# Two residual additions of a tile row moved from VectorE to accumulating DMA copies issued by GpSimd

## The diff under test

For the tiles from the third on (t >= 2) two additions of 128x1024 elements leave VectorE. Instead of adding the mixed rows into x, VectorE signals that they are mixed, and GpSimd issues a copy from SBUF to SBUF that adds them into x. Instead of loading the old rows into a buffer and adding them, GpSimd issues a copy from DRAM that adds them into x once VectorE has normalised the tile. ScalarE's squares wait for the first copy. VectorE's statistics wait for the second one, and stand behind the division of their step instead of right behind the normalisation.

```diff
 def square_scalar(act, b, r, group, t):
     f = group * NB + t
-    act.wait_ge(r.added.sem, added_at(r, f))
+    if summed_by_dma(group, t):
+        act.wait_ge(r.added_dma[t % 2].sem, r.added_dma[t % 2].at(t // 2 - 1))
+    else:
+        act.wait_ge(r.added.sem, added_at(r, f))
...
-    if t > 0:
+    if t > 0 and not summed_by_dma(group, t):
         v.wait_ge(r.mixed.sem, r.mixed.at(f))
         v.tensor_tensor(tile_of(b, t), tile_of(b, t), flat(back[:, 0, :, :]), ALU.add).then_inc(r.added.sem, 1)
...
+def wait_closed(eng, r, t):
+    if summed_by_dma(1, t):
+        eng.wait_ge(r.x_dma[t % 2].sem, r.x_dma[t % 2].at(t // 2 - 1))
+    else:
+        eng.wait_ge(r.x.sem, r.x.at(t))
+
+
+def summed_by_dma(group, t):
+
+    return group == 1 and t >= 2
...
     def old_rows(t):
         if t >= CLOSE_BUFS:
-            sp.wait_ge(r.x.sem, r.x.at(t - CLOSE_BUFS))
+            wait_closed(sp, r, t - CLOSE_BUFS)
...
-        sp.dma_start(b.x_old[t % CLOSE_BUFS][:, :, :], rows_of(dram.x, t)).then_inc(r.closing[t].sem, 16)
+        if not summed_by_dma(1, t):
+            sp.dma_start(b.x_old[t % CLOSE_BUFS][:, :, :], rows_of(dram.x, t)).then_inc(r.closing[t].sem, 16)
...
-def m_gpsimd(g, b, r, p, m):
+def m_gpsimd(g, b, r, p, m, x_rows):
...
+    def add_old(t):
+        g.wait_ge(r.xn.sem, r.xn.at(NB + t))
+        g.dma_start(by_chunk(tile_of(b, t)), rows_of(x_rows, t), accum_op=ALU.add).then_inc(r.x_dma[t % 2].sem, 16)
+
+    def add_picks(t):
+        g.wait_ge(r.mixed.sem, r.mixed.at(NB + t))
+        g.dma_start(tile_of(b, t), flat(back_of(b, 1, t)[:, 0, :, :]), accum_op=ALU.add).then_inc(r.added_dma[t % 2].sem, 16)
+
     for j in range(-FRONT + 1, NB):
+        if is_tile(j + FRONT - 2) and summed_by_dma(1, j + FRONT - 2):
+            add_old(j + FRONT - 2)
+        if is_tile(j + FRONT - 1) and summed_by_dma(1, j + FRONT - 1):
+            add_picks(j + FRONT - 1)
         if is_tile(j + FRONT - 2):
             rs(j + FRONT - 2)
         if is_tile(j + FRONT - 1):
...
-        v.tensor_tensor(tile_of(b, t), tile_of(b, t), flat(b.x_old[t % CLOSE_BUFS][:, :, :]), ALU.add).then_inc(r.x.sem, 1)
+        if not summed_by_dma(1, t):
+            v.tensor_tensor(tile_of(b, t), tile_of(b, t), flat(b.x_old[t % CLOSE_BUFS][:, :, :]), ALU.add).then_inc(r.x.sem, 1)
 
     def stats(t):
         par = t % 2
-        v.wait_ge(r.x.sem, r.x.at(t))
+        wait_closed(v, r, t)
...
         if is_tile(j + FRONT - 2):
             finish(j + FRONT - 2)
-            stats(j + FRONT - 2)
+            if not summed_by_dma(1, j + FRONT - 2):
+                stats(j + FRONT - 2)
         if is_tile(j + FRONT - 1):
             mix_vector(v, b, r, 1, j + FRONT - 1)
...
             divide(j - 1)
...
+        if is_tile(j + FRONT - 2) and summed_by_dma(1, j + FRONT - 2):
+            stats(j + FRONT - 2)
         if is_tile(j - 2):
             project(j - 2)
```

More of the change, by code:

```diff
@@ L3133, in program @@
                        picked=(1, 2), counted=(1, 2), ranked=(1, 2), expert=(1, 2), hot_at=(1, 8), hot_in=(1, 8), hot_turn=(1, 8), hot_part=(1, 8),
-                       inverse=(1, 2 * len(HOT_GROUPS)), inverted=(1, 2 * len(HOT_GROUPS)), gather_at=(1, 2), scatter_at=(1, 2), weighed=(CT, 2 * NB), mixed=(CT, 2 * NB), added=(1, 2 * (NB + CT - 1)), ss=(CT, 2 * NB),
-                       x=(1, NB))
+                       inverse=(1, 2 * len(HOT_GROUPS)), inverted=(1, 2 * len(HOT_GROUPS)), gather_at=(1, 2), scatter_at=(1, 2), weighed=(CT, 2 * NB), mixed=(CT, 2 * NB), added=(1, 2 * (NB + CT - 1) - NB + 2), ss=(CT, 2 * NB),
+                       x=(1, 2))
         rb = Names()
@@ L3155, in program @@
         rb.scattered = [signal(f"moe_scattered{i}", 16 * QB) for i in range(SENDS)]
+        rb.closing[2:] = [Signal(sig.sem, 32, sig.credit) for sig in rb.closing[2:]]
+        rb.added_dma = [Signal(rb.gathered[i].sem, 16, landed_all(2, i)) for i in range(2)]
+        rb.x_dma = [Signal(rb.gathered[i].sem, 16, landed_all(2, i)) for i in range(2, 4)]
         common = signals("prep_", dict(shift=1, rs=1, xn=KD, h=CT, var=1, hT_ps=KD, stats=CT, mv=CT))
@@ L3214, in gpsimd_c @@
         def gpsimd_c(g, link):
-            m_gpsimd(g, bC, rb, rp, rc)
+            m_gpsimd(g, bC, rb, rp, rc, dram.x)
         def scalar_c(act):
@@ L3235, in program @@
         rd.row_kept = [rb.row_kept[i].again(NB) for i in range(2)]
-        rd.loaded = [rb.closing[4 + i].again(1) for i in range(4)]
+        rd.loaded = [rb.closing[4 + i].again(1, 48) for i in range(4)]
         rd.fetched = [rb.closing[i].again(1, 16 * PICKS) for i in range(4)] + [s.load_c[i].again(1, 16 * PICKS) for i in range(4)]
-        rd.gathered = [Signal(rb.gathered[i].sem, 16 * GROUP * QBD, landed_all(2, i)) for i in range(4)] + [signal(f"d_gathered{i}", 16 * GROUP * QBD) for i in range(4, 6)]
+        rd.gathered = [Signal(rb.gathered[i].sem, 16 * GROUP * QBD, landed_all(2, i) + 16 * (NB // 2 - 1)) for i in range(4)] + [signal(f"d_gathered{i}", 16 * GROUP * QBD) for i in range(4, 6)]
         rd.scattered = [Signal(rb.scattered[i].sem, 16 * QBD, landed_all(2, i)) for i in range(4)]
```

## What the kernel has to compute

```python
for j in range(C):                       # C = 2 rounds
    residual = xf
    ...                                  # routing, top-2 experts, shared experts
    z = combined + share_out
    y = residual + z
    y = y * jax.lax.rsqrt(jnp.mean(y * y, axis=-1, keepdims=True) + EPS) * norm_w[j]
    xf = y
...
x = x + gb * _L0_ffn_ref(h, ...)         # gb: gate of the residual
...
h = _layernorm(x, axis=-1) * (1 + ca) + sa
x = x + ga * _L1_attn_ref(h, ...)        # softplus features, sums over heads, division, output product
```

## The kernel as it stood

| | |
|---|---|
| median of 3 runs | 1878.57 us (1874.12 to 1884.97) |
| the profiled execution's own time | 1878.38 us |
| its span | 1876.4 us |
| PE, DVE, ACT, POOL busy, share of the span | 90%, 73%, 54%, 40% |
| granted TensorE clock over the span | 0.945 |
| 1377 to 1410 us: DVE busy | 31.39 of 33 us |
| 1445 to 1480 us: PE busy, DVE busy | 35.00 and 29.28 of 35 us |

### Its profile

How to read it: one execution, slowest core, us unless ns; L and a number is a source line. 1 busy time by engine, 2 the same in 40 slices (tenths; PEclk the granted TensorE clock), 3 DMA queues, 4 the chain that set the end, 5 groups by cost and what they waited for, 6 DMA issues and landing times.

```text
span 1876.4 us, 31002 instructions
## 1 busy us (share of the span) xinstructions
PE 1689.3 (90%) x10718; PEld 1490.2 (79%) x10718; DVE 1368.5 (73%) x2574; ACT 1007.4 (54%) x2036; POOL 753.9 (40%) x844
## 2 busy tenths in 40 slices
PE   5799999999999989999979899997699886999990
PEld 4588888888888878898868789896376785999990
DVE  4665565566545888778776978777898878888876
ACT  4353344335323334655565356653787464888872
POOL 2122233223222113777611167774221134788740
PEclk8899999999998999999979999998799977999995
DMA  4200000000013322666654146665600025887848
GB/s 168 67 1 13 11 0 11 11 0 11 11 55 97 113 98 70 202 209 216 194 172 146 54 131 212 212 205 185 192 1 1 1 89 174 280 273 272 274 147 277
DMA packets 145209, 227.77 MB, mean 121 GB/s; under 512 B 27588, under 2 KB 102598, under 8 KB 140102
## 3 DMA queue, kind: packets, MB, share of 16 engines
q1 hardware_dynamic: 123398, 167.07, 27.0%
q0 software_dynamic: 21696, 59.27, 9.7%
HBM read 173.05 MB, written 52.71 MB: 120 GB/s over the span
## 4 chain that ended last, share of the span: by engine, by line
PE 75%; DVE 14%; ACT 4%; issue 3%; POOL 2%; DMA 1%; SPq 0%; DVEq 0%; POOLq 0%; ACTq 0%
PE bank L201 50%; PE bank L2291 4%; PE bank L1351 3%; PE bank L462 2%; PE bank L515 2%; PE bank L482 2%; PE bank L499 1%; PE bank L1360 1%; PE bank L423 1%; PE bank L507 1%; PE bank L2773 1%; PE bank L1271 1%; DVE d_back L2924 1%; DVE a_xx L800 1%; PE bank L268 1%
## 5 line engine op out<-in xcount | busy, mean ns | idle before, releaser
L201 PE MATMUL bank<-gT_hi,w_hi 128*128 128x512 f32 (+1 forms) x592 | 237.4, 401 | 0.5 <-DVE gT_lo L1704 0.5
L201 PE MATMUL bank<-gT_hi,w_lo 128*128 128x512 f32 (+1 forms) x592 | 228.6, 386 | 0.0
L201 PE MATMUL bank<-gT_lo,w_hi 128*128 128x512 f32 (+1 forms) x592 | 228.5, 386 | 0.0
L212 POOL TENSOR_TENSOR spare_g<-neg_half 128x1 f32<-128x1 f32 x80 | 20.2, 252 | 492.8 <-ACT a_sg L597 65.2
L1976 POOL DMA_INDIRECT got<-b_rows,b_gather_i x148 | 153.5, 1037 | 110.1 <-issue 42.5
L1704 DVE TENSOR_TENSOR gT_lo<-bank,gT_hi 128x512 fp32r<-128x512 f32 (+1 forms) x148 | 91.1, 650 | 108.9 <-ACT gT_hi L1501 80.3
L201 PEld LDWEIGHTS bank<-gT_hi,w_lo 128*128 128x128 f32 x592 | 113.6, 192 | 24.3
L1533 ACT ACTIVATE m_hi<-gs 128x512 fp32r<-128x512 f32 (+1 forms) x116 | 68.4, 596 | 116.2 <-DVE gs L1712 66.0
L201 PEld LDWEIGHTS bank<-gT_hi,w_hi 128*128 128x128 f32 x592 | 114.0, 193 | 18.8 <-DVE gT_lo L1704 0.6
L201 PEld LDWEIGHTS bank<-gT_lo,w_hi 128*128 128x128 f32 x592 | 114.2, 193 | 18.5
L201 PE MATMUL bank<-w_hi,m_hi 128*128 128x256 f32 x424 | 119.2, 281 | 2.9 <-DVE x L1732 2.9
(11 more groups left out here) (492 smaller groups left out, 5471.6 us busy)
## 6 DMA issues: line engine op xcount, KB each, us to landing
v_raw<-in_units SPq DMA_DIRECT2D x39, 1024.0 KB, 4.9
w_raw<-in_units SPq DMA_DIRECT2D x56, 256.0 KB, 4.3
shared<-in_units SPq DMA_DIRECT2D x40, 256.0 KB, 3.5
b_rows<-x SPq DMA_DIRECT2D x16, 512.0 KB, 3.1
got<-b_rows SPq DMA_DIRECT2D x16, 512.0 KB, 5.2
d_back<-d_kept SPq DMA_DIRECT2D x16, 512.0 KB, 8.8
close_back<-b_kept SPq DMA_DIRECT2D x14, 512.0 KB, 7.3
w_raw<-b_folded SPq DMA_DIRECT2D x26, 256.0 KB
```

The lines of the kernel that those rows point to most:

```text
L201: ins = pe.matmul(out, a, b, start=first and n == 0, stop=last and n == of - 1)
```

## Expected

The prediction took VectorE to bound the stage's middle, with no slack at the start to hide a copy. It summed 7 us at the start and about 1 us elsewhere to 1886 us, 8 times in 10 between 1874 and 1902 us.

## Measured

The kernel now needs 0.56% more time.

The changed kernel took 1887.6 us in the median of 13 runs (1880.03 to 1891.56), the kernel before 1875.95 us in 13 runs (1873.12 to 1884.97). The ratio is 1.0056 with a 95% interval of 1.004 to 1.0071, so the kernel became slower by 10.5 us (7.5 to 13.3). The profiled executions have spans of 1886.5 and 1876.4 us.

The account below looks back on a forecast made before the run.

Parts of the forecast that it names:

- VectorE sets the pace in the middle, and TensorE allows about 1.5 us less: Middle of the stage: VectorE paces steps of 19.9 us; of 2.4 us removed, TensorE lets 1.4 to 1.6 us be kept.
- At most 5 us are to be had: Middle of the stage: the most that could be gained over the three or four steps that VectorE bounds.
- The statistics wait for the copy about as long as VectorE was relieved: Middle steps: VectorE has 3.9 us of work while the old rows' copy lands, so stands still 2 to 4 us.
- an estimate of 6 to 8 us: Landing time estimated for the old rows' adding copy issued by GpSimd; a plain 512 KB load takes 5.2 us.
- the forecast from 2 us gained to 6 us lost: Middle of the stage: the range expected once VectorE's relief and its waits for copies are set against each other.
- The last step loses 2 us: Last step of the kind in the stage's middle: another 2 us lost, beside the middle's own range.
- The start loses 6 to 8 us: Pipeline start: third tile's squares wait for the first copy, its statistics for the second; 6 to 8 us lost.
- forecast 4 to 6: Pipeline start: ScalarE's squares of the third tile wait 4 to 6 us longer than with VectorE's addition.
- The sum, 8 us: Whole kernel: 7 us lost at the start and about 1 us in the rest, 8 us slower.

## Looking back

### Why the prediction was right, and where its terms were off

In what follows, the stage is the time from the first tile's normalisation to the last softplus product (176.5 us before, 181.5 us after), and the start is its two steps from the second tile to the fourth.

The main cause of the slowdown is the time that an adding copy of 512 KB takes to land, 4.7 us for the first one from SBUF and 5.8 us in the median from DRAM, in front of instructions that had waited only for an addition of 1.22 us. With the copies cut to 64 KB (the rest of each sum left out), and all else the same, those from DRAM landed in 2.7 us, the stage took 176.8 us and the kernel 0.9993 of the time before (0.9975 to 1.0012) instead of 1.0056. Behind the first step, in which no copy is waited for, the stage lost 4.5 us, and the waits for copies stand where it lost them. How the rest of the 10.5 us comes about is shown only in part (see what stays open).

- **VectorE sets the pace in the middle, and TensorE allows about 1.5 us less.** Right for three of the four full steps. With the two additions on VectorE cut to one column, two steps were 18.27 and 18.26 us against 19.99, the one from the fourth to the fifth tile 18.45 against 20.14, and the one from the fifth to the sixth 20.66 against 20.67. "At most 5 us are to be had" was too low: that kernel's stage was 7.4 us shorter, since the start also gained, 1.1 and 1.7 us.
- **The statistics wait for the copy about as long as VectorE was relieved.** Right in two of the four full steps, and the landing was sized a little high: an estimate of 6 to 8 us stood against 5.7 to 6.2 us. In these two steps VectorE idled for 2.4 and 2.0 us, 1.75 and 1.32 us of it for the copy and the rest for TensorE's denominators, where 2.4 us had been freed. In the two others TensorE's denominators were waited for instead, for 2.8 us each, and no copy. The four full steps gained 1.2 us, within the forecast from 2 us gained to 6 us lost.
- **The last step loses 2 us.** What was lost there is 1.4 us, in the tail, from the eighth tile's normalisation to the last softplus product.
- **The start loses 6 to 8 us, as its first copy and then its second are waited for with nothing beside them.** This is the term that was mis-sized; its mechanism was right for the first copy. The squares of the third tile waited 3.7 us longer than before (forecast 4 to 6), and the step to the third tile grew by 3.2 us. The statistics of that tile then stood still for 4.8 us for the second copy, but the step to the fourth tile grew by 1.1 us only: meanwhile TensorE made queries and keys of the first tile and ScalarE worked on them, and the chain of waits runs through these and not through the second copy. Together the two steps lost 4.3 us. With the copies from the fifth tile on, these steps were as long as before.
- **The sum, 8 us.** The stage lost 5.0 us in the trace and the kernel 10.5 us (7.5 to 13.3) in the times. That the forecast of 1886 us is so near the 1887.6 us is in part luck: its 8 us were put wholly into the stage, where only 5.0 us are seen, and a loss outside the stage was not forecast at all.

On the price of a copy, the Trainium skill, page "DMA: Bandwidth & Descriptors", section "Anatomy of one DMA — SWDGE (gpsimd) path", gives about 2.0 us plus the bytes over 436e3 bytes per us for a copy issued by GpSimd; by this, an estimate, 512 KB land in 3.2 us and 64 KB in 2.2 us. The traces come near it at the small size (2.7 us) and not at the large one (5.8 us): here an adding copy from DRAM costs 3.1 us more for 448 KB more, and the measurement decides.

**What stays open.** The 10.5 us of the times are more than the 5.0 us of the stage. Ahead of the stage the instructions are the same in all kernels, and its start scatters with no order by what was changed: it lies at 1305.6 us with the mixed rows alone by copies, 1306.1 with copies of 64 KB, 1307.3 with the additions cut to one column, 1307.6 with the late statistics alone, 1308.4 in the kernel before, 1308.7 with copies from the fifth tile on, 1311.5 in the kernel after and 1312.0 us with the old rows alone by copies. So the 3.1 us there speak of single executions, not of the change.

Behind the stage there is more to it. From the last softplus product to the end took 388.3 us in each of the three kernels whose copies were absent or small (additions cut to one column, late statistics alone, 64 KB) and 390.8 to 395.6 us in the four with full copies; the kernel before, though, took 391.6 us. The longer ones go with a lower granted clock of TensorE (2.4 GHz where it is 1, 1.2 GHz where it is 0.5). These are the last 60 us of the stage and the 50 us behind it (busy time of PE, its weight loads, DVE, ACT and POOL with their instructions, granted clock, DMA share, GB/s), first of the kernel before:

```profile
1424.85:1484.85 60.00, 56.90 (x275) 42.35 (x273) 52.64 (x92) 40.06 (x61) 6.86 (x12) 1.00 0.00 1
1484.85:1534.85 50.00, 41.86 (x282) 39.34 (x283) 42.43 (x132) 28.45 (x93) 18.28 (x36) 0.86 0.16 57
```

Of the kernel after:

```profile
1432.98:1492.98 60.00, 54.17 (x262) 39.87 (x260) 50.08 (x90) 39.14 (x56) 6.69 (x11) 0.99 0.06 10
1492.98:1542.98 50.00, 43.01 (x271) 40.40 (x271) 41.64 (x130) 27.61 (x89) 18.31 (x36) 0.78 0.15 54
```

Of the kernel with copies of 64 KB:

```profile
1422.95:1482.95 60.00, 56.84 (x273) 41.98 (x271) 51.46 (x92) 39.74 (x60) 8.25 (x13) 1.00 0.01 2
1482.95:1532.95 50.00, 41.79 (x284) 39.41 (x285) 42.57 (x133) 28.49 (x95) 18.27 (x36) 0.87 0.16 58
```

In the kernel after and in the two others whose old rows came by full copies (alone, or from the fifth tile on), TensorE was busy for 53.9 to 54.5 of these 60 us, and the clock behind the stage was 0.78 to 0.81. In the other five it was busy for 56.0 to 56.9 us, and the clock was 0.84 to 0.87. The kernel with the mixed rows alone by copies is one of these five (56.8 us, 0.84).

That the clock is lower with full copies is not the chance of one execution. Over whole executions it was 0.943 in the mean of the 13 of the kernel after and 0.944 to 0.945 in the three other kernels with full copies, 27 executions; it was 0.948 in the mean of 44 of the kernel before and 0.949 in the three without copies or with small ones, 27 executions. Among executions of one and the same kernel, a clock lower by 0.001 went with 0.8 us more. By this, an estimate, the 0.005 between after and before stand for about 4 us, some of which may already be in the stage's 5.0. Which of the waits lowers the clock, and how much of the time comes from it, no run here separates. The 3.0 us of the late statistics alone stay open altogether: the clock there was 0.949, no lower than before, and the profiled execution was shorter than that of the kernel before.

### What to carry to other kernels

An addition given to a DMA copy frees its engine, but its result comes one landing later: 1.22 us on VectorE became 5.0 to 6.5 us. Before such a move, count for every reader of the result the work that stands between the producer and it, above all in the first tiles of a pipeline, where nothing stands there, and in the last, where the other work has run out. Where the reader has less work than a landing, the engine idles for what it was relieved of; starting later in the pipeline gave back 6.0 us of the time here, from the ratios. Copies of 64 KB gave back 11.8 us, but they left out seven eighths of each sum, so that is a bound and not what a kernel that does all the work would gain.

### What the runs showed of the hardware

In one trace here an adding copy from DRAM into SBUF moved its bytes more slowly than plain loads did. With the old rows alone by copies and the mixed rows added on VectorE, the DMA rates in slices of 0.5 us, 1334 to 1354 us (tenths busy above, GB/s below), show the adding copy first and the plain loads of picked rows behind it:

```profile
DMA  0000000000000599999600063999993000000000
GB/s 0 0 0 0 0 0 0 0 0 0 0 0 0 57 119 180 197 203 201 90 2 0 10 61 70 377 383 379 387 356 107 0 0 0 0 0 0 0 0 0
```

The DMA engines are as busy in both, but the adding copy reaches 203 GB/s and the plain loads 387. In the kernel after, GpSimd was held for 0.86 to 1.02 us by each issue from SBUF and for 1.34 to 1.37 us by each from DRAM. GpSimd itself was idle ahead of each of them, but the issue is the first part of the landing. The adding copy in these slices was issued at 1338.36 us and held GpSimd for 1.46 us; its bytes moved from about 1340.5 to 1344 us.
